# Last layer of a four-layer network: the third chunk of the shared expert is computed before the routed expert blocks instead of after them

**Profile.** How to read it: one execution, slowest core, us unless ns; L and a number is a source line. 1 busy time by engine, 2 the same in 40 slices (tenths; PEclk the granted TensorE clock), 3 DMA queues, 4 the chain that set the end, 5 groups by cost and what they waited for, 6 DMA issues and landing times.

```text
span 2100.3 us, 25792 instructions
## 1 busy us (share of the span) xinstructions
PE 1769.0 (84%) x9054; PEld 1087.4 (52%) x9054; DVE 1149.6 (55%) x2206; ACT 890.6 (42%) x1397; POOL 857.1 (41%) x810
## 2 busy tenths in 40 slices
PE   6936999958966988857996887899999989996998
PEld 3426899936744222243553455555445545554664
DVE  5742554467786666741224498556565555545335
ACT  3312443313368877621221455445555345431361
POOL 2162111114497554330003354466565555673305
PEclk9867999979987999978998998799999999998999
DMA  9431332020000000061111100000000000002354
GB/s 360 177 103 55 117 106 95 17 102 1 13 8 1 3 6 6 14 263 43 36 36 60 46 1 1 31 1 0 1 1 0 1 1 0 1 30 83 119 159 128
DMA packets 62741, 116.75 MB, mean 56 GB/s; under 512 B 8239, under 2 KB 51491, under 8 KB 60056
## 3 DMA queue, kind: packets, MB, share of 16 engines
q1 hardware_dynamic: 54552, 94.92, 13.0%
q0 software_dynamic: 8064, 20.19, 3.0%
HBM read 71.22 MB, written 44.89 MB: 55 GB/s over the span
## 4 chain that ended last, share of the span: by engine, by line
PE 69%; DVE 12%; POOL 7%; ACT 5%; issue 5%; DMA 2%; SPq 0%; POOLq 0%; ACTq 0%; DVEq 0%
PE psum L151 65%; POOL arena L1759 3%; DVE arena L2292 2%; ACT arena L1549 2%; POOL xb L1012 1%; DVE arena L2356 1%; DVE arena L172 1%; DVE arena L156 1%; POOL arena L1768 1%; DVE arena L2299 1%; PE psum L653 1%; DVE rounded L880 1%; DVE arena L1137 1%; ACT rounded L2193 1%; POOL arena L1775 1%
## 5 line engine op out<-in xcount | busy, mean ns | idle before, releaser
L151 PE MATMUL psum<-arena 128*64 128x512 f32 (+21 forms) x5109 | 1191.2, 462 | 144.5 <-DVE arena L1668 20.5
L151 PEld LDWEIGHTS psum<-arena 128*128 128x128 f32 (+8 forms) x5109 | 566.9, 165 | 652.5 <-issue 429.9
L151 PE MATMUL psum<-rounded 128*128 128x270 f32 (+6 forms) x2688 | 495.6, 338 | 27.5 <-DVE rounded L880 19.6
L151 PEld LDWEIGHTS psum<-rounded 128*128 128x128 f32 (+3 forms) x2688 | 387.4, 191 | 137.1 <-issue 48.0
L2384 POOL TENSOR_TENSOR arena<-arena 128x1024 f32<-128x1024 f32 (+1 forms) x112 | 265.7, 2372 | 135.3 <-ACT arena L2334 133.3
L2334 ACT ACTIVATE arena<-psum 128x1024 f32<-128x1024 f32 x144 | 147.2, 1022 | 180.4 <-PE psum L151 179.7
L2292 DVE TENSOR_REDUCE arena<-psum 128x1 f32<-128x512 f32 x256 | 163.5, 682 | 94.9 <-PE psum L151 93.7
L1549 ACT ACTIVATE arena<-psum,arena 128x1024 f32<-128x1024 f32 (+1 forms) x192 | 156.3, 909 | 48.6 <-PE psum L151 48.5
L832 POOL DMA_INDIRECT arena<-yb,arena x48 | 46.7, 973 | 250.2 <-DMA yb<-arena 236.5
L1775 POOL TENSOR_TENSOR arena<-arena 128x256 f32<-128x256 f32 x128 | 95.3, 766 | 118.8 <-ACT arena L1549 118.1
L1165 POOL DMA_INDIRECT yt<-arena x40 | 39.8, 994 | 211.2 <-DVE arena L1128 209.0
(11 more groups left out here) (268 smaller groups left out, 1911.8 us busy)
## 6 DMA issues: line engine op xcount, KB each, us to landing
arena<-in_w SPq DMA_DIRECT2D x8, 2048.0 KB, 8.3
arena<-xb SPq DMA_DIRECT2D x70, 128.0 KB, 2.2
yb<-arena SPq DMA_DIRECT2D x70, 128.0 KB, 1.7
arena<-in_w1u SPq DMA_DIRECT2D x4, 2048.0 KB, 15.1
xb<-arena SPq DMA_DIRECT2D x3, 2048.0 KB, 16.0
xb<-arena SPq DMA_DIRECT2D x2, 2064.0 KB, 32.1
arena<-xb SPq DMA_DIRECT2D x8, 516.0 KB
yt<-arena SPq DMA_DIRECT2D x2, 2048.0 KB, 15.6
```

What stands on the lines that cost most here:

```text
L151: return e.matmul(o, l, r, start=start, stop=stop, skip_group_check=True)
```

**Timings so far.**

- time, median of 3: 2099.34 us (2092.31 to 2102.22)
- the profiled execution's own time: 2102.13 us
- its span: 2100.3 us
- PE busy: 1769.0 us, 84%
- DVE busy: 1149.6 us, 55%
- POOL busy: 857.1 us, 41%
- PE in the chain that ended last: 69% of the span

**Computes.**

```python
def _L3_ffn_ref(x, gate_w, w1, w2, sfc1, sfc2, sfc3):
    shared = einsum('bls,ds->bld', silu(einsum('bld,sd->bls', x, sfc1)) * einsum('bld,sd->bls', x, sfc2), sfc3)
    logits = einsum('bld,ed->ble', x, gate_w)
    top_w, top_idx = top_k(logits, 2)
    top_w = softmax(top_w, axis=-1)
    ...
    dispatch = zeros((T, E), xf.dtype).at[arange(T)[:, None], idx].add(wk)
    h = silu(einsum('td,ehd->teh', xf, w1))
    moe = einsum('teh,te,edh->td', h, dispatch, w2)
    return moe.reshape(B, L, D) + shared
...
x = x + tanh(g_ffn[3]) * _L3_ffn_ref(_layernorm(x), ...)
```

**Modification.** The first three chunks of the shared expert now stand ahead of the expert blocks on TensorE, ScalarE and VectorE, and only the fourth behind them. The waits that guard the first block follow: they now ask for 12 hidden pieces and 12 finished down tiles instead of 8 and 8. The program of GpSimd, the buffers of the gathers and the transfers are the same.

```diff
--- before.py
+++ after.py
@@ -2628,7 +2628,7 @@
             pe_totals(e, 16, 32, f3_w)
             e.wait_ge(s_w3, 32)
             e.wait_ge(s_slot, 5)
-            for c in range(2):
+            for c in range(3):
                 pe_shared(e, c)
 
             def turn(j):
@@ -2657,12 +2657,12 @@
 
             def down(j):
                 e.wait_ge(s_ba, 23 + j + 1)
-                e.wait_ge(s_bo, 23 + j - 1) if j >= 2 else e.wait_ge(s_yd, 48)
+                e.wait_ge(s_bo, 23 + j - 1) if j >= 2 else e.wait_ge(s_yd, 52)
                 mm(e, psum[:, 6 + j % 2, 0:256], f3_HTT[:, j % 2, :],
                    f3_W2[:, bass.ds(regs[j], 1), :].rearrange("p e n -> p (e n)"), True, True).then_inc(s_bd, 1)
 
             regs = {}
-            e.wait_ge(s_hs, 8)
+            e.wait_ge(s_hs, 12)
             turn(0)
             turn(1)
             e.wait_ge(s_wm, 208)
@@ -2679,13 +2679,12 @@
             e.wait_ge(s_bh_, 23 + NB3)
             e.wait_ge(s_ba, 23 + NB3)
             e.wait_ge(s_bo, 23 + NB3)
-            for c in range(2, 4):
-                pe_shared(e, c)
+            pe_shared(e, 3)
 
         def act_ffn3(e):
             e.wait_ge(s_gx, 3)
             e.activation(f3_GW, f3_GW, ACT.Exp).then_inc(s_ge, 1)
-            for c in range(2):
+            for c in range(3):
                 act_shared(e, c)
 
             def keep(j):
@@ -2711,8 +2710,7 @@
                     if y >= 3:
                         e.wait_ge(s_rout[y % 3], ROUT3[y % 3] + 16 * (y // 3))
                     e.activation(f3_Y[:, y % 3, :], psum[:, 6 + y % 2, 0:256], ACT.Copy).then_inc(s_bo, 1)
-            for c in range(2, 4):
-                act_shared(e, c)
+            act_shared(e, 3)
 
         def dve_ffn3(e):
             for t in range(12, NT):
@@ -2747,7 +2745,6 @@
                     if y >= 2:
                         e.wait_ge(s_bd, 23 + y - 1)
                     e.tensor_copy(f3_HTT[:, y % 2, :], psum[:, 4 + y % 2, 0:128]).then_inc(s_ba, 1)
-            dve_shared(e, 2)
             for f in range(4):
                 dve_shared_up(e, 3, f)
                 dve_experts(e, 2 * f)
```

**After the run.** Change in run time: +0.95%.

The kernel after takes 2117.15 us (median of 10 runs, 2111.97 to 2124.48), the kernel before 2098.28 us (median of its 10 runs on the same occasions). The ratio is 1.0095 with a 95% interval of 1.0081 to 1.011: slower by 0.95%, or 0.0095 x 2098.28 = 19.9 us by the ratio and 18.9 us by the medians.

The account below looks back on a forecast made before the run. The prediction took the third chunk to delay the blocks and the gathers to bound the end: 21.8 us lost less 4.1 us recovered, 17.7 us more, giving 2117 us, range 2110 to 2122 us.

Parts of the forecast that it names:

- The scatter is already hidden behind two chunks, so the blocks start 21.8 us later: Before the expert blocks: a third chunk fills no idle time, so blocks and first gather start 21.8 us later.
- The scatter lands at about 1967.3 and chunk 1, the second, ends at 1971.05: Before the blocks: last scatter starts at 1964.86, lands 2.4 us later, before TensorE finishes chunk 1.
- The gathers do not shorten: Behind the blocks: 32 gathers still need 39.2 us with one chunk beside them; the opposing case was about 21.8 us.
- The end is handed from VectorE's adds behind the last chunk to the gathers: Kernel's end: adds ended it at 2098.2 before; after, last gather starts at 2112.6 and one add ends at 2115.9.
- 4.1 us recovered at the end: Behind the blocks: time regained with one chunk instead of two beside the gathers, subtracted from the 21.8 us lost.

**Why the prediction was right, and where its sum was off.**

**The main cause.** A chunk (the shared expert of 512 tokens) costs TensorE 21.8 us. Ahead of the expert blocks the third chunk fills no idle time, so the blocks and all behind them start 21.8 us later. Behind the blocks GpSimd's 32 gathers take 39 us by themselves, so taking a chunk away there gives back only 1.7 us. Left out altogether instead of moved, the third chunk makes the kernel 2.3 us faster than before (ratio 0.9989); moved ahead, the same kernel is 19.9 us slower (ratio 1.0095). The difference, 22.2 us, is one chunk on TensorE, which the traces show as 21.8 us.

**"The scatter is already hidden behind two chunks, so the blocks start 21.8 us later": right.** TensorE's first work on an expert block, turning it, moved from 1970.9 to 1992.8 us. With one chunk ahead instead of two TensorE stood idle for 20.3 us until the sorted rows were back. Counted from the start of the last scatter, the first turn comes after 4.7 us with one chunk ahead, 6.0 us with two and 27.8 us with three: the second chunk costs 1.3 us there, the third 21.8 us.

**"The scatter lands at about 1967.3 and chunk 1, the second, ends at 1971.05": one step was left out.** After the landing SyncE still loads the first sorted block before TensorE can turn it. In the kernel before, the loads of line L2555 (ns min/median/max of the issue, first and last start in us, and us to landing):

```profile
L2555 SPq DMA_DIRECT2D arena<-xb x47: 319/432/1183, 1967.4 to 2040.4; - x47
DMA to landing us min/median/max: 2.1/2.2/3.1
```

With the median the first block was there at about 1967.4 + 2.2 = 1969.6 us. TensorE was 1.3 us late for it, and not 3.8 us as the two times of the forecast have it. This changed nothing in the sum, as the second chunk ended later still.

**"The gathers do not shorten": right.** First to last gather took 39.2 us before and 38.9 us after. With the chunk beside them left out too, the kernel took 2118.7 us instead of 2117.15, no difference clear of the noise, and GpSimd was busy with the gathers for 30.35 us in both. Each gather is 0.95 us plus 0.30 us to the next. Such a row ends before its data is there: the landing is 2.9 us after the issue. The Trainium skill, Perfetto Trace Analysis, section "DMA Instruction — SWDGE (GPSIMD)", says the same, that the end which the profiler reports is that of descriptor generation and not of the movement; by that, the trace agrees (0.95 us against 2.9 us).

**"The end is handed from VectorE's adds behind the last chunk to the gathers": right, and the number of gathers is what counts.** With 16 gathers instead of 32, four open at a time, the kernel with the chunk moved took 2098.78 us, no more than the kernel before (ratio 0.9999): 16 x 1.25 us = 20 us gone.

**"4.1 us recovered at the end": too large, it is 1.7 us.** This is the term of the sum that was mis-sized. The forecast ended the kernel with a landing, an add and the same 2.1 us for the last store as before. That part held: the last add ended at 2117.6, and SyncE with the last store landed at 2119.5. But the program also ends only when GpSimd has gone through a drain (an instruction at the end of every engine's program), and that took longer. Instructions at the end of the program in the kernel before:

```profile
L80 POOLq DRAIN  x1: 9875/9875/9875, 2088.6 to 2088.6; - x1
L80 SPq DRAIN  x1: 7/7/7, 2100.1 to 2100.1; - x1
```

and in the kernel after:

```profile
L80 POOLq DRAIN  x1: 9788/9788/9788, 2111.9 to 2111.9; - x1
L80 SPq DRAIN  x1: 7/7/7, 2119.5 to 2119.5; - x1
```

Before, the drain ended at 2098.5 and SyncE at 2100.1, so it was hidden by 1.6 us. After, it ended at 2121.7 and SyncE at 2119.5, so it set the end. The chain of waits stops with the last add at 2117.6 and has of the drain only a piece of 1.25 us before the last gather; the instructions of the program's end show the rest. With the last adds ending 1.3 us later, the span still ended 7.8 us after the last gather's start. The sum with this term is 21.8 - 1.7 = 20.1 us, against 19.9 us measured by the ratio; the forecast of 17.7 us more was 2.2 us short of it. That its 2117 us is the measured median to 0.2 us is luck: the medians differ by only 18.9 us, and the forecast was counted from 2099.3 us, 1.1 us above the median that more runs gave.

**What stays open.** Why the drain takes 9.7 us was not tried. Its row begins at 2111.9, 2.2 us before that of the last gather (2114.14), so its length is not what it adds; it ended 4.7 us after the last landing (2114.14 + 2.90). Nor was which of the block loads' waits (single ones of 3.0 to 4.2 us, one to four of them in the chain of each trace) make the stretch of the blocks 79.6 to 83.1 us long.

**What to carry to other kernels.**

Work that fills gaps has a right place on each side of a serial stage. Measure the gap first: the distance from the end of the filler to the landing that releases the next stage (here the rows were back 1.3 us before the second chunk ended, so nothing was left), and compare it with the idle time that the move opens elsewhere. Where a chain of gathers ends a kernel, count its issue steps and the drain behind it, and shorten those; moving the work beside it gives only the few microseconds by which it sticks out.

**What the runs showed of the hardware.**

- GpSimd's drain at the end of the program ended 7.6 to 7.7 us after the start of its last gather in each of the six traces with 32 gathers (drains of 9.7 to 9.9 us) and 6.2 to 6.4 us after it in the two with 16 (8.4 and 6.7 us). In the kernel after this was longer than landing, add and store together, which were done 5.4 us after that start.
- The step of an indirect gather of 128 rows of 1 KB is 1.25 us (0.95 + 0.30) with four open and 1.65 us with two, where the trace shows it waiting for landings (2.9 us each). The Trainium skill, DMA: Bandwidth & Descriptors, section "Anatomy of one DMA — SWDGE (gpsimd) path", gives 2.0 us plus the bytes divided by 436e3 (in us) for one DMA issued from GpSimd; for the 131072 bytes of a gather that is an estimate of 2.3 us, below the 2.9 us of the trace, which decides.
- In the stretch of the gathers the granted clock of TensorE was 0.82 on average with one chunk beside them, and 0.52 with none, where TensorE was idle: nearly all of that stretch at the lower of its two levels (1.2 GHz). It cost nothing there, as TensorE was not what the end waited for. After 20.3 us of idle time TensorE ran at 0.50 for its first 3.3 us and turned the first blocks in 1.09 us instead of 0.60.
